# Attention outputs divided by their sums as features by tokens, without transpositions, in a two-layer cross-attention kernel

## The diff under test

The steps `out1` and `out2` are gone. In the cross attentions the two heads that share the partitions are multiplied in one matmul with 128 rows (the values of one head in the upper 16 columns, of the other in the lower ones, zeros elsewhere), and a second matmul with ones in the same pattern writes each head's sum under all its 16 features, in the other half of the bank. VectorE takes the reciprocal of that and multiplies, out of PSUM, into the operand of the projection. In self attention VectorE spreads the row of sums over its strip of 32 partitions with a shuffle, takes the reciprocal, and multiplies by it and by a 0/1 mask; half of each strip stays zero, so the projection has four matmuls of 128 rows for a tile of tokens in place of two. The first three (`out3a`) do not wait for the last four heads. ScalarE's copies `pv`, `val` and `out2` go. One product onto the stacked queries (`nstack:sa:0`) goes from ScalarE to VectorE, and the orders of all engines are new.

```diff
-NEG_BY_ACT = (0,)
+NEG_BY_ACT = ()
...
-    vc = {i: new(f"vc_{i}", [128, VN]) for i in ("xa", "xb")}
+    vc = {i: new(f"vc_{i}", [128, H // 2, VW]) for i in ("xa", "xb")}
+    ones_v = new("ones_v", [128, VW])
+    parity = new("parity", [128, 2])
...
@@ POOL, at the start
-                nc.gpsimd.memset(vc[i][:], 1.0).then_inc(S("vc_set"), 1)
+                nc.gpsimd.memset(vc[i][:], 0.0).then_inc(S("vc_set"), 1)
+            nc.gpsimd.memset(ones_v[:], 0.0).then_inc(S("ones_zero"), 1)
+            pool.wait_ge(S("ones_zero"), 1)
+            for r in range(2):
+                nc.gpsimd.memset(ones_v[NK * r:NK * r + NK, HD * r:HD * r + HD], 1.0).then_inc(S("ones_set"), 1)
...
@@ PE, values of self attention
-                        h = 4 * qd + j
-                        mm = nc.tensor.matmul(bank(pv)[VW * j:VW * j + VW, 0:Q], vx[:, kt, h * VS:h * VS + VW],
+                        a = (4 * qd + j) * VS - HD * (qd % 2)
+                        mm = nc.tensor.matmul(bank(pv)[VW * j:VW * j + VW, 0:Q], vx[:, kt, a:a + VW],
...
@@ PE, values of the cross attentions
-                        for hl in range(2):
-                            h, r = 8 * m + 2 * j + hl, NK * hl
-                            mm = nc.tensor.matmul(o[VW * j:VW * j + VW, hl, 0:n], vc[inst][r:r + NK, h * VS:h * VS + VW],
-                                                  xprobs[inst, b][r:r + NK, m, j, c_], start=True, stop=True,
-                                                  tile_position=(r, VW * j))
+                        for n_, of in enumerate((vc[inst][:, 4 * m + j, :], ones_v[:])):
+                            mm = nc.tensor.matmul(o[VW * j:VW * j + VW, n_, 0:n], of, xprobs[inst, b][:, m, j, c_],
+                                                  start=True, stop=True, tile_position=(0, VW * j))
                     mm.then_inc(done(key), 1)
-                elif name == "out1":
...
-                elif name == "out2":
...
+                elif name == "out3a" or st.startswith("out3:sa"):
+                    t = int(rest[1])
+                    acc = (f"out3:sa:{t}", b)
+                    if name == "out3a":
+                        wait_weights(pe, "o1")
+                        o = claim(pe, acc)
+                        for qd in range(3):
+                            drained(pe, (f"pv:sa:{qd}", b))
+                    else:
+                        o = bank(acc)
+                        drained(pe, ("pv:sa:3", b), T - 1 - t)
+                    for qd in range(3) if name == "out3a" else (3,):
+                        mm = nc.tensor.matmul(o[:, 0:D], o_sa[:, qd, t * 128:t * 128 + 128], weight("o1", qd // 2, 0, D),
+                                              start=(qd == 0), stop=(qd == 3), skip_group_check=True)
+                    if name == "out3":
+                        mm.then_inc(done(acc), 1)
                 elif name == "out3":
...
-                    drained(pe, (f"out2:{inst}:{set_of(inst, t)}", b))
+                    for m in range(F):
+                        drained(pe, (f"val:{inst}:{m}:{set_of(inst, t)}", b))
...
@@ ACT
-                elif name == "pv":
-                    o = filled(act, key)
-                    nc.scalar.copy(o_sa[:, int(rest[1]), :], o[:, 0:Q]).then_inc(release(key), 1)
-                elif name == "val":
...
-                elif name == "out2":
...
@@ DVE
-                elif name == "out1":
...
-                elif name == "out2":
...
+                elif name == "val":
+                    inst, m, c = rest[0], int(rest[1]), int(rest[2])
+                    c_, n = columns(inst, c)
+                    o, sums = filled(dve, key), oc[inst, b][:, m, 0, c_]
+                    nc.vector.reciprocal(sums, o[:, 1, 0:n]).then_inc(S(f"sums_{inst}{b}{m}{c}"), 1)
+                    dve.wait_ge(S(f"sums_{inst}{b}{m}{c}"), 1)
+                    nc.vector.tensor_tensor(o_t[inst, b][:, m, c_], o[:, 0, 0:n], sums, ALU.mult).then_inc(release(key), 1)
+                elif name == "pv":
+
+                    qd = int(rest[1])
+                    c_ = slice(0, Q) if qd < 3 else slice(int(rest[2]) * 128, int(rest[2]) * 128 + 128)
+                    o = filled(dve, (f"pv:sa:{qd}", 0))[:, c_]
+                    at_ = HD - qd % 2
+                    nc.vector.stream_shuffle(sums_sa[:, qd, c_], o, [at_] * VW).then_inc(S("sums_sa"), 1)
+                    n_sums += 1
+                    dve.wait_ge(S("parity_set"), 1)
+                    dve.wait_ge(S("sums_sa"), n_sums)
+                    nc.vector.reciprocal(sums_sa[:, qd, c_], sums_sa[:, qd, c_]).then_inc(S("sums_sa"), 1)
+                    n_sums += 1
+                    dve.wait_ge(S("sums_sa"), n_sums)
+                    nc.vector.scalar_tensor_tensor(out=o_sa[:, qd, c_], in0=o, scalar=parity[:, qd % 2:qd % 2 + 1],
+                                                   in1=sums_sa[:, qd, c_], op0=ALU.mult, op1=ALU.mult).then_inc(
+                                                       release((f"pv:sa:{qd}", 0)), 1)
...
@@ SEQUENCE, PE, from the last scores of self attention to the MLP of block 1
-        val:sa:2:1 val:sa:2:2 exp:sa:3:2 exp:sa:3:3 ext:1 val:sa:2:3 val:sa:3:0 val:sa:3:1 val:sa:3:2 val:sa:3:3
-        spread:1 out1:sa:0 out1:sa:1 out2:sa:0 out2:sa:1 out3:sa:0 out3:sa:1 lt:b2:0 lt:b2:1 q:xb:0 q:xb:1 max:xb:0:0
...
+        val:sa:2:3 val:sa:3:0 val:sa:3:1 val:sa:3:2 val:sa:3:3 out3a:sa:0 out3:sa:0 out3a:sa:1 out3:sa:1 lt:b2:0 cv:xb
+        q:xb:0 lt:b2:1 max:xb:0:0 max:xb:1:0 q:xb:1 neg:xb:0 kq:xb:0:0 max:xb:1:1 max:xb:0:1 exp:xb:0:0 kq:xb:1:1
...
@@ SEQUENCE, POOL, the last lines
-        scal:1:1 ln:b2:0 ln:b2:1 scal:1:3 int:7 lb:b2:0 int:8 int:9 int:10 int:11 lb:b2:1 int:12 int:13 int:14 int:15
-        int:16 int:17 ln:b3:0 ln:b3:1 lb:b3:0 lb:b3:1 lb:b1:0' int:18 int:19
+        int:7 scal:1:1 ln:b2:0 ln:b2:1 scal:1:3 int:8 lb:b2:0 int:9 int:10 int:11 lb:b1:0' lb:b2:1 int:12 int:13
+        int:14 int:15 ln:b3:0 ln:b3:1 lb:b3:0 int:16 lb:b3:1 int:17 int:18 int:19
...
@@ the host's order of the weight rows
-    order_ = ((h_ // 8 * 8 + h_ % 4 * 2 + h_ // 4 % 2)[:, None] * HD + d_).reshape(-1)
-    a["L0_xattn_Wproj"] = a["L0_xattn_Wproj"][order_]
-    a["L1_xattn_o2_w"] = a["L1_xattn_o2_w"][:, order_]
+    order_ = ((h_ // 8 * 8 + h_ % 2 * 4 + h_ % 8 // 2)[:, None] * HD + d_).reshape(-1)
+    a["L1_xattn_o1_w"] = a["L1_xattn_o1_w"][:, order_]
```

More of the change, by code:

```diff
@@ L177 @@
 SHARED = {"lz:a1": 2, "lz:a3": 2, "lz:b1": 2, "lz:b2": 1, "lz:b3": 1, "lh": 1, "ll": 1, "neg:sa": 3, "hid": 1, "ctxa": 1, "set:sel": 1, "set:section": 1}
-ROW_TILES = {"max": 1, "exp": 1, "kq": 1, "val:sa": 2, "val:xa": 3, "val:xb": 3, "stk": 4}
+ROW_TILES = {"max": 1, "exp": 1, "kq": 1, "val:sa": 2, "val:xa": 2, "val:xb": 2, "stk": 4}
 SWITCH = 0.2
 SWITCH_32 = 0.36
+SWITCH_IN = 0.0
 def switch(a, b):
-    return SWITCH_32 if 4 in (a, b) else SWITCH
-SEEN = {"val:xb": -0.19, "pv:sa": -0.19, "lz:b2": -0.14, "lz:b3": -0.14, "out1:sa": -0.11, "out1:xb": -0.11, "neg:xa": 0.2}
+    return SWITCH_IN if not a else SWITCH_32 if 4 in (a, b) else SWITCH
+SEEN = {"pv:sa": -0.3, "lz:b2": -0.24, "lz:b3": -0.24, "out1:sa": -0.16, "out1:xb": -0.16, "neg:xa": 0.2, "max:sa": 0.08,
+        "neg:sa": -0.06}
+SEEN_PE = {"max": 0.06, "exp:sa": 0.1, "exp:xa": 0.13, "val:xa": 0.11, "out1": 0.07, "out3:xa": 0.1, "stk": 0.09, "down0": 0.08,
+           "k:sa": 0.06, "lt:a1": 0.07}
 def mode_of(st):
@@ L230, in add @@
         if lat is None:
-            lat = LAT[eng] + (SEEN.get(stage(st), 0.0) if eng in (ACT_, DVE_) else 0.0)
+            seen = SEEN if eng in (ACT_, DVE_) else SEEN_PE if eng == PE else {}
+            lat = LAT[eng] + seen.get(stage(st), seen.get(st.split(":")[0], 0.0))
         self.tasks[key] = [us, lat, list(deps), list(claim), list(free), list(behind)]
@@ L266, in graph @@
     set_mask = add(DVE_, "set:mask", 0, 0.25)
-    set_sel = add(DVE_, "set:sel", 0, 2.3)
-    set_section = add(DVE_, "set:section", 0, 0.85)
+    set_sel = add(DVE_, "set:sel", 0, 1.17)
+    set_section = add(DVE_, "set:section", 0, 1.14)
     for n, (n0, n1) in enumerate(SWEPT):
@@ L361, in outputs @@
             for t in tiles:
[L362 to L367, removed]
+                if inst == "sa":
+                    add(PE, f"out3a:sa:{t}", b, 3 * F4, last[c] + [weights(PROJ[inst])], claim=[(f"out3:sa:{t}", b)])
             for t in tiles:
@@ L370, in outputs @@
                 ln = LN_OF[inst]
-                add(PE, f"out3:{inst}:{t}", b, 2 * F4, both + [weights(PROJ[inst])], claim=[key])
+                if inst == "sa":
+                    add(PE, f"out3:sa:{t}", b, F4, [(DVE_, f"pv:sa:3:{t}", b), (PE, f"out3a:sa:{t}", b)])
+                else:
+                    add(PE, f"out3:{inst}:{t}", b, 2 * F4, last[c] + [weights(PROJ[inst])], claim=[key])
                 add(DVE_, f"out3:{inst}:{t}", b, dve_us(D), [(PE, f"out3:{inst}:{t}", b),
@@ L400, in cross_attention @@
```

(116 more changed lines are left out.)

101 lines of the change are left out of this document (25 added, 76 removed).

## The computation

```python
# block 0
q = layernorm(x) @ Wq;  k, v = split(layernorm(ctx) @ Wkv)
o = softmax(q k^T * 16**-0.5) v                  # per head
x = x + (o @ Wproj + bproj)
x = x + (gelu(layernorm(x) @ W1 + b1) @ W2 + b2)  # 1024 hidden
# block 1, every weight passed through an 8-bit fake quantisation
n = layernorm(x)
x = x + linear(softmax(q1(n) k1(n)^T * 16**-0.5) v1(n), o1_w, o1_b)          # self attention, 512 keys
x = x + linear(softmax(q2(layernorm(x)) k2(ctx)^T * 16**-0.5) v2(ctx), o2_w, o2_b)
h, g = split(linear(layernorm(x), ff1_w, ff1_b));  x = x + linear(h * gelu(g), ff2_w, ff2_b)
```

## The kernel as it stood

| | |
|---|---|
| median of 3 runs | 146.86 us (145.91 to 147.88) |
| the profiled execution | 145.64 us |
| its span, slowest core (core 0) | 143.5 us; the other cores 141.5 to 141.9 us |
| granted TensorE clock, mean | core 0: 0.976; the others 0.997 to 1.000 |
| TensorE busy | 136.3 us (95%), 1222 matmuls, of them 112 filler (18.4 us) |
| VectorE busy | 106.0 us (74%) |
| ScalarE busy | 94.9 us (66%) |
| GpSimd busy | 66.2 us (46%) |
| chain that ended last | PE 70%, DVE 14%, ACT 7%, issue 5%, POOL 3% |

### Its profile

The page is one execution under the profiler, slowest core; times in us unless marked ns, Lnnn a source line. Parts: engine busy times, 40 slices in busy tenths (PEclk is TensorE's granted clock), DMA queues, the critical chain, the costliest instruction groups (busy, mean ns, idle before and its releaser), DMA issues.

```text
span 143.5 us, 3425 instructions; the slowest of 8 cores (141.5 to 143.5 us)
## 1 busy us (share of the span) xinstructions
PE 136.3 (95%) x1222; PEld 110.8 (77%) x1222; DVE 106.0 (74%) x238; ACT 94.9 (66%) x185; POOL 66.2 (46%) x119
## 2 busy tenths in 40 slices
PE   7899999999999999999999899999999999999992
PEld 7887674768899999987767666555687887889991
DVE  5878567887759999888999987698267622682872
ACT  4024668753789619987897775799612779658960
POOL 7301199951549988993054000000145973938300
PEclk9999999999999999999999975799999999999999
DMA  5899799993000000000000000000000000000002
GB/s 125 194 323 324 202 325 355 331 359 126 2 0 7 0 0 0 0 5 0 5 0 0 0 2 5 0 0 5 0 5 0 2 0 5 0 0 5 0 0 73
DMA packets 2767, 9.98 MB, mean 70 GB/s; under 512 B 448, under 2 KB 768, under 8 KB 2112
## 3 DMA queue, kind: packets, MB, share of 16 engines
q1 hardware_dynamic: 2672, 9.73, 21.7%
q10 hardware_dynamic: 80, 0.05, 0.1%
HBM read 9.51 MB, written 0.26 MB: 68 GB/s over the span
## 4 chain that ended last, share of the span: by engine, by line
PE 70%; DVE 14%; ACT 7%; issue 5%; POOL 3%; DVEq 0%; ACTq 0%; POOLq 0%
PE banks L1153 20%; PE banks L1450 8%; PE banks L1467 5%; PE banks L1384 4%; PE banks L1167 4%; PE banks L1319 3%; DVE negmax_of L1816 3%; ACT probs L1637 3%; PE banks L1409 3%; PE banks L1399 3%; PE banks L1479 3%; PE banks L1216 2%; PE banks L1287 2%; PE banks L1371 2%; PE banks L1274 2%
## 5 line engine op out<-in xcount | busy, mean ns | idle before, releaser
L1816 DVE TENSOR_REDUCE negmax_of<-banks 128x4 f32<-128x1024 f32 x16 | 19.2, 1220 | 1.6 <-PE banks L1274 1.3
L1167 PE MATMUL banks<-filler 128*128 128x128 f32 x112 | 18.4, 310 | 1.0 <-DVE filler L1671 1.0
L1167 PEld LDWEIGHTS banks<-filler 128*128 128x128 f32 x112 | 16.3, 219 | 1.9 <-DVE filler L1671 1.0
L1637 ACT ACTIVATE probs<-banks 128x1024 f32<-128x1024 f32 x16 | 15.3, 1033 | 3.3 <-PE banks L1319 3.2
L1080 POOL TENSOR_TENSOR xs<-xs,rows 128x256 f32<-128x256 f32 x16 | 11.4, 734 | 6.5 <-DVE lo_a L1778 3.6
L1088 POOL TENSOR_TENSOR w_lo<-w,w_hi 128x512 fp32r<-128x512 f32 x8 | 10.0, 1276 | 6.7 <-ACT w_hi L1504 6.7
L1119 POOL TENSOR_TENSOR qs<-extremes 128x8 f32<-128x8 f32 (+1 forms) x2 | 0.4, 201 | 26.5 <-DVE extremes L1950 26.5
L1094 POOL TENSOR_TENSOR hid_lo<-hid,hid_hi 128x256 fp32r<-128x256 f32 x16 | 11.6, 748 | 1.8 <-ACT hid_hi L1658 1.7
L1933 DVE TENSOR_REDUCE ext<-raw 128x1 f32<-128x1024 f32 (+2 forms) x10 | 11.8, 1204 | 0.5 <-DMA raw<-in_w_dram 0.5
L1931 DVE TENSOR_REDUCE ext<-raw 128x1 f32<-128x1024 f32 (+2 forms) x10 | 11.8, 1210 | 0.0
L1653 ACT ACTIVATE hid<-banks,vec 128x256 f32<-128x256 f32 x16 | 7.4, 474 | 5.2 <-PE banks L1153 5.1
(11 more groups left out here) (227 smaller groups left out, 378.9 us busy)
## 6 DMA issues: line engine op xcount, KB each, us to landing
raw<-in_w_dram SPq DMA_DIRECT2D x3, 1024.0 KB, 23.1
w<-in_w_dram SPq DMA_DIRECT2D x2, 1024.0 KB, 11.2
raw<-in_w_dram SPq DMA_DIRECT2D x4, 512.0 KB, 17.7
rows<-in_rows_dram SPq DMA_DIRECT2D x1, 640.0 KB, 14.5
xs<-in_x_dram SPq DMA_DIRECT2D x2, 256.0 KB, 4.7
w<-in_w_dram SPq DMA_DIRECT2D x2, 256.0 KB, 5.4
w<-in_w_dram SPq DMA_DIRECT2D x2, 192.0 KB, 5.4
out_dram<-xs SPq DMA_DIRECT2D x2, 128.0 KB, 1.8
```

The lines of the kernel that those rows point to most:

```text
L1167: nc.tensor.matmul(o[:, 0:WARM_N], filler[:], filler[:], start=True, stop=True)
L1637: nc.scalar.activation(dst, o, ACT.Exp, scale=SCALE).then_inc(release(key), 1)
L1816: nc.vector.tensor_reduce(negmax_of[:, g, t, 4 * qd:4 * qd + 4].rearrange("p (h par) -> p par h", par=2), o.rearrange("p par (h k) -> p pa ...
```

## Measured

The kernel now needs 10.1% more time.

The change makes the kernel slower: 159.94 us (159.14 to 160.22) against 146.38 us, ratio 1.101, 95% interval 1.0946 to 1.1074. A fourth run of the changed kernel (168.79 us, with cores 4 to 7 at granted clocks of 0.79 to 0.81) was in a slower state of the chip and is left out of the range, and every ratio and interval in this document is taken from undisturbed runs alone. The profiled execution took 159.67 us; the spans of its cores are 153.8 to 157.8 us and their granted TensorE clocks 0.935 to 0.967.

The account below looks back on a forecast made before the run. It took TensorE to set the time, partly filler and waiting behind each attention's normalisation. Terms of 2 + 1.2 + 0.5 + 1 + 0.3 = 5 us off 146.86 us gave 141.9, predicted as 142.0 us, range 138.8 to 146.8.

Parts of the forecast that it names:

- strongest way to the other side: VectorE: a wide reciprocal costs several copies and delays the scores and the MLP, 148.5 us; slower by over 2% 0.08.
- the first attention: First cross attention: transpositions and most filler go, value products double; 2 us off in all.
- the relief of ScalarE: ScalarE loses four copies and one stack product to VectorE, nearly full in the score stage; 0.5 us off.
- 1.2 us had been forecast: Self attention, last value product to projection: three VectorE operations replace the 2.5 us wait; 1.2 us off.
- 0.3 us at most: Second cross attention: fewer weight conversions stand ahead of the norm on GpSimd; some 0.3 us off.
- 1.0 us had been forecast: Second cross attention, value products to projection: reciprocal and product take about 0.8 us, doubled products give back 0.6; 1 us off.

## Review

### Why the forecast of a faster kernel was wrong

**The main cause.** The changed kernel was slower by 10% (159.94 us against 146.38 us) because the reciprocals of the softmax sums moved from 16 columns to 128 or 256. A reciprocal of 128 x 256 takes 1.75 us where a copy of that shape out of PSUM takes 0.42 us; thirteen of them, of 128 or 256 columns, take 18.0 us, and TensorE stood idle for 9.8 us behind them, in seven waits, where with copies in their place it was 0.7 us. With nothing but those thirteen made copies, which leaves out the division, the changed kernel took 139.5 us, 4% less than before the change. With nothing but wide reciprocals put into the kernel before, that one took 163.1 us in place of 145.6.

**The step that failed.** The forecast of 142.0 us (range 138.8 to 146.8) put the reciprocals of 128 columns at about the price of a copy: 1.1 us with handovers for shuffle, reciprocal and product in self attention, 0.8 us for reciprocal and product in the second cross attention. One reciprocal of 128 columns alone takes 0.95 us. For the seven of 256 columns, four in the first cross attention and three in self attention, 12.3 us in all, the sum had no term. VectorE's part was thus too small by 13.8 us (17.97 us of reciprocals where copies take 4.14 us), much of it in places where TensorE had no other work to do. The forecast named a reciprocal "several times" as long as a copy as its strongest way to the other side, with 148.5 us, and gave a slower kernel a chance of 0.08. The mechanism was that one, with 4.2 times a copy at 256 columns; besides delaying the scores of self attention it made TensorE wait ahead of the projections. Its size was wrong by more than 11 us.

**The number was there to be read.** The trace of the kernel before has the same operation in small shapes, on VectorE, by form:

```profile
L1876 DVE RECIPROCAL rsum_sa<-banks 128x16 f32<-128x16 f32 x2 | 0.5, 252 | 0.4 <-PE banks L1409 0.4
...
L1960 DVE RECIPROCAL qs<-qs 128x2 f32<-128x2 f32 x1 | 0.2, 155 | 0.0
```

From 2 to 16 columns it grows by 97 ns, 7 ns a column. Carried on to 256 columns that is 1.9 us, an estimate from these rows; 1.75 us was measured. A copy out of PSUM grows by about 1.05 ns a column (0.283 us for 128, 0.418 us for 256), the reciprocal by 6.2 ns (0.950 and 1.749 us), 5.9 times as much. At 16 columns the difference hides in the fixed part of about 0.15 us: a copy of 128 x 16 takes 0.175 us in the changed kernel, the reciprocal 0.25 us. The Trainium skill, page "VectorE: DVE Perf Modes", section "First, the fixed hardware budget", says that the reciprocal is an iterated divide, with a repeat count of 8, in the same pipe that does a simple operation in one slice. The trace agrees in that a column costs more than in a simple operation, 5.9 times as much as in a copy.

**Why 13.8 us became 20.4 us.** Each microsecond of reciprocal cost about 1.5 us of kernel: copies in place of 5.8 us of it in self attention made the changed kernel 8.5 us faster, copies in place of another 8.0 us in the cross attentions another 12.0 us, and 12.0 us more of it made the old kernel 17.5 us slower. Most of the surcharge is TensorE's clock. The builder places filler matmuls where it expects TensorE to wait, and it, too, counts the reciprocal like a copy. So TensorE went idle for up to 3.65 us with few fillers, and the granted clock between 35 and 45 us was 0.77 of full speed, between 105 and 115 us 0.69, that is, part of the time at 1.2 GHz in place of 2.4 GHz. With 86 more fillers, placed for the true durations, the kernel took 155.4 us, 4.6 us less. In its fastest run (153.7 us) every core had the full clock, and there the cores took 13.8 us longer than with copies (medians 151.3 and 137.5 us), as much as the reciprocals are longer than copies. So at full clock a microsecond of reciprocal cost about a microsecond, and what came on top was lost clock: 6.0 us between this run and the profiled one of the changed kernel (159.7 us). In the other three runs with more fillers some cores were still at 0.986 to 0.989 and the time was about 155.5 us. No run had its orders planned anew for the true durations, so whether that would win part of the 13.8 us back stays open. The Trainium skill, page "TensorE: Matmul & The Clock Gate", section "What's actually happening", says that the clock is set by how busy TensorE is; the two stretches, at 0.77 and 0.69 without the added fillers and at 1.00 with them, agree.

**What was right, and what was luck.** Without the price of the reciprocals the change does win time, as the kernel with copies in their place shows. It was 6.1 us faster than the kernel before (139.5 against 145.6 us on the same chip), where 5 us had been forecast. A core at full clock, though, went from 141.7 to 137.5 us, which is 4.2 us; the rest goes with the slowest cores of the kernel before, which had spans of 143 to 144 us and, in five of its seven runs there, a clock of 0.976 to 0.988. The value products of the first cross attention went from 2.5 to 5.2 us, doubled as forecast. The other terms did not fall where they were put. Up to the end of the value products of self attention 1.2 us were won, where 2.5 us had been forecast for the first attention and the relief of ScalarE. Behind these value products 1.2 us had been forecast, and the addition of the first tile onto the tokens did come 1.7 us sooner (2.0 in place of 3.7 us); but the norm of the second tile was only 0.2 us sooner. From there to the value products of the second cross attention 1.1 us were won, for which the forecast had 0.3 us at most; the new orders are a likely source, but no run shows it. From the start of these value products to the projection it was 1.8 us, where 1.0 us had been forecast. That the total came near 5 us is in part luck. How the 1.2 us divide among the missing transpositions, the relieved ScalarE and the new orders stays open.

### What to carry to other kernels

Before a reciprocal moves to another layout, count its columns: here it costs 6 to 7 ns a column against 1 ns for a copy, so the sums should be inverted while each is there once, as 16 columns, not repeated under every feature. Two transpositions that look like pure overhead can be what keeps an expensive operation narrow. And read the price of an operation from its own rows, in several shapes; a row of a copy of the same shape prices only copies. Where TensorE waits longer than planned, part of the loss is its clock, and filler there gave back 4.6 of 20.4 us, 6.0 us in the run in which every core kept the full clock.

### What the runs showed of the hardware

In the float32 shapes that ran here, all on 128 partitions, the reciprocal's duration went by the columns and hardly by where the input lay: 1.749 us out of PSUM and 1.753 us out of SBUF for 128 x 256, and 1.741 to 1.752 us where the input repeats each of 16 sums 16 times. A shuffle of 128 x 256 out of PSUM took 0.44 us, near a copy (0.42 us), a product (0.42 us) and a product with mask (0.48 us) of that shape. The same 48 value matmuls of self attention took 4.85 us after TensorE had been idle for 3.65 us, in a stretch with a granted clock of 0.69, and 2.80 us where filler had kept the clock at 1.00.
